# Moving the transposes of the next unit between the two contractions of a step, and their PSUM copy ahead of the squares

## The diff under test

In each step from 1 to 14, TensorE transposes unit n + 1 before the second contraction of unit n - 1 and no longer behind it. In the same steps ScalarE copies these transposes (`fill(n + 1)`) before the squares of unit n and the second sum of unit n - 1. No instruction is added or taken away, and all waits stay as they are.

```diff
@@ scalar engine @@
                 if n >= 1:
                     sum_y(n - 1, 0)
+                if 1 <= n < NU - 1:
+                    fill(n + 1)
                 square(n)
                 if n >= 1:
                     sum_y(n - 1, 1)
-                if 1 <= n < NU - 1:
-                    fill(n + 1)
                 if n >= 2:
                     for l in halves_of(n - 2):
                         sum_prod(n - 2, l)
@@ tensor engine @@
                 if first >= 2:
                     spread_rows(n - 2)
+                if 1 <= first < NU - 1:
+                    transpose(n + 1, 1 - v, r + v)
                 if first >= 1:
                     contract(n - 1, 1 - v, 1)
-                if 1 <= first < NU - 1:
-                    transpose(n + 1, 1 - v, r + v)
                 if isinstance(n, int):
                     tower_step(n)
                 layer_u(n, v)
```

## The program it belongs to

```python
def _L0_rec_ref(x, Ws, bs):              # x: (512, 16, 256)
    xk = x
    outs = []
    for i in range(n_layers):            # 3
        z = jnp.einsum('bfe,bge->bfge', x, xk).reshape(B_, F_ * F_, E_)
        z = jnp.swapaxes(z, 1, 2)
        z = jnp.einsum('bcl,oc->bol', z, Ws[i]) + bs[i][None, :, None]
        z = jax.nn.relu(z)
        z = jnp.sum(z, axis=-1)
        outs.append(z)
        xk = jnp.broadcast_to(z[:, :, None], (B_, F_, E_))
    return jnp.concatenate(outs, axis=1)
e = jnp.stack([tbl_0[ids[:, 0]], ..., tbl_15[ids[:, 15]]], axis=1)
z = _L0_rec_ref(e, L0_rec_Ws, L0_rec_bs)
h = jnp.concatenate([z, dense_ctx], axis=1)
h = jnp.maximum(h @ W_top1 + b_top1, 0.0)
h = jnp.maximum(h @ W_top2 + b_top2, 0.0)
y = h @ W_top3
```

## Where the time went without the edit

| | |
|---|---|
| device time, median of 3 | 172.84 us (172.41 to 173.5) |
| profiled execution, its own time | 172.7 us |
| its span in the profile | 170.9 us |
| granted TensorE clock, mean | 0.98 of full speed |
| busy: TensorE, VectorE, ScalarE, GpSimd | 138.2, 144.9, 126.3, 121.3 us |

### One profiled run, no edit

The page is one execution under the profiler, slowest core; times in us unless marked ns, Lnnn a source line. Parts: engine busy times, 40 slices in busy tenths (PEclk is TensorE's granted clock), DMA queues, the critical chain, the costliest instruction groups (busy, mean ns, idle before and its releaser), DMA issues.

```text
span 170.9 us, 6453 instructions
## 1 busy us (share of the span) xinstructions
PE 138.2 (81%) x2728; PEld 93.3 (55%) x2728; DVE 144.9 (85%) x136; ACT 126.3 (74%) x441; POOL 121.3 (71%) x84
## 2 busy tenths in 40 slices
PE   0045998988787878788878888999898999993985
PEld 0024566746464646464645454857474867663963
DVE  2269986999999999999999999999999978396330
ACT  3020454586979797979797979798999998887261
POOL 1777989898989888888888888888888993000000
PEclk9999999999999999999999999999999999995699
DMA  2343643131313130303030304040404000000000
GB/s 56 90 126 95 183 156 96 35 92 36 92 35 92 33 92 29 94 25 102 17 106 12 111 8 119 2 123 8 118 9 112 14 4 6 4 0 2 4 0 0
DMA packets 5274, 9.98 MB, mean 58 GB/s; under 512 B 2180, under 2 KB 2948, under 8 KB 5253
## 3 DMA queue, kind: packets, MB, share of 16 engines
q0 software_dynamic: 3072, 8.39, 17.2%
q1 hardware_dynamic: 2036, 1.29, 2.7%
q10 hardware_dynamic: 144, 0.00, 0.0%
HBM read 9.68 MB, written 0.00 MB: 57 GB/s over the span
## 4 chain that ended last, share of the span: by engine, by line
PE 44%; DVE 20%; ACT 19%; issue 8%; POOL 4%; DMA 3%; DVEq 1%; ACTq 0%
PE Y L627 24%; DVE PR L311 13%; ACT prod L387 8%; ACT XT L357 7%; PE T L592 5%; DVE prod L503 4%; POOL X L329 4%; PE ZB L648 4%; PE T L688 3%; ACT Y L378 2%; PE Y L633 2%; PE YD L670 2%; DMA X<-in_table,idx 2%; PE YD L688 2%; DMA vocab_sb<-in_vocab 1%
## 5 line engine op out<-in xcount | busy, mean ns | idle before, releaser
L311 DVE TENSOR_TENSOR PR<-T,XT 128x1024 f32<-128x1024 f32 (+2 forms) x72 | 101.1, 1450 | 7.3 <-ACT XT L357 7.3
L627 PE MATMUL Y<-PR,w_sb 128*32 128x272 f32 x1024 | 66.4, 400 | 12.9 <-DVE PR L311 12.5
L329 POOL DMA_INDIRECT X<-in_table,idx x64 | 61.3, 958 | 20.8 <-issue 16.2
L387 ACT ACTIVATE prod<-prod,bias_sb 128x256 f32<-128x256 f32 x122 | 60.1, 496 | 5.0 <-DVE prod L503 5.0
L311 POOL TENSOR_TENSOR PR<-XT 128x2048 f32<-128x2048 f32 (+2 forms) x16 | 59.7, 3740 | 0.3
L627 PEld LDWEIGHTS Y<-PR,w_sb 128*32 128x32 f32 x1024 | 31.2, 111 | 35.8 <-issue 12.5
L503 DVE TENSOR_TENSOR prod<-U,ZB 128x2048 f32<-128x2048 f32 (+1 forms) x18 | 35.6, 1982 | 3.4 <-PE ZB L648 3.3
L378 ACT ACTIVATE Y<-Y,bias 128x136 f32<-128x136 f32 x64 | 21.6, 337 | 14.3 <-PE Y L633 14.3
L592 PE MATMUL T<-ident_sb,X 128*128 128x128 f32 x128 | 21.7, 314 | 12.4 <-DMA X<-in_table,idx 12.4
L357 ACT ACTIVATE XT<-T 128x1024 f32<-128x1024 f32 (+1 forms) x17 | 16.6, 975 | 18.2 <-PE T L592 13.3
L592 PEld LDWEIGHTS T<-ident_sb,X 128*128 128x128 f32 x128 | 17.5, 211 | 14.1 <-issue 10.1
(11 more groups left out here) (48 smaller groups left out, 68.3 us busy)
## 6 DMA issues: line engine op xcount, KB each, us to landing
X<-in_table,idx POOLq DMA_INDIRECT x64, 2.8
w_sb<-in_w SPq DMA_DIRECT2D x1, 512.0 KB, 4.0
w_sb<-in_w SPq DMA_DIRECT2D x1, 224.0 KB, 3.3
sel_sb<-in_sel SPq DMA_DIRECT2D x1, 128.0 KB, 2.8
ident_sb<-in_ident SPq DMA_DIRECT2D x1, 64.0 KB, 1.9
w1l_sb<-in_w1l SPq DMA_DIRECT2D x1, 64.0 KB
w2l_sb<-in_w2l SPq DMA_DIRECT2D x1, 64.0 KB
w_sb<-in_w SPq DMA_DIRECT2D x1, 64.0 KB
```

Of the source, the lines that this page charges most:

```text
L311: return eng.tensor_tensor(pr, x0.broadcast_to(shape), x1.broadcast_to(shape), ALU.mult)
L329: pool.indirect_dma_start(out=X[:, n % NV, g, :], out_offset=None, in_=table, in_offset=bass.IndirectOffsetOnAxis(ap=idx[:, NT * n + g:NT ...
L387: last = act.activation(q, q, ACT.Relu, bias=bias_sb[:, l + 1:l + 2], accum_out=to)
L627: pe.matmul(Y[TR * j:TR * j + TR, h, 0:YC], w0_sb[:, c, :], PR[:, v, h, c, CB * j:CB * (j + 1), :].rearrange("q b s -> q (b s)"), start=c ...
```

## Forecast, written ahead of the run

VectorE (8.5 us a step, no gap) and GpSimd (about 8.65) were taken as full in the middle, TensorE as gapless near the end. The start's gain being lost, 172.84 + 1.5 = 174.3 us, range 172.4 to 175.7.

## Measured

Slower: a run takes 1.3% more time than it did.

The changed kernel took 174.57 us (median of 10 runs, 173.25 to 175.56) against 172.46 us before (10 runs in the same comparison): a ratio of 1.0128, 95% interval 1.009 to 1.0166, slower by 2.1 us. The profiled execution took 175.12 us with a span of 173.3 us, against 172.7 and 170.9 us before: 2.4 us in both.

The account below looks back on a forecast made before the run.

Parts of the forecast that it names:

- GpSimd's gathers keep their times: Middle of the kernel: GpSimd is full with gathers and products, so its gathers keep their times whatever TensorE does.
- The start gains about 2 us, and it is lost: Start, unit 2: about 2 us of VectorE's 2.45 us wait go, but are lost, as gathers are tied to GpSimd.
- In the middle it costs about 0.5 us on TensorE: nothing yet: Middle steps: transposes wait for gathered rows, about 0.5 us on TensorE, which has 1.3 us to spare before VectorE's products.
- The last transposes cost 1.5 us, which go to the end one for one: Last transposes: last gather lands at 133.3; TensorE through at 136.1, before 134.6; 1.5 us go to the end undiminished.
- The rival, that ScalarE's copy ahead of the squares and the second sum makes the loss: From follow-up runs, not the prediction: ScalarE's order makes the loss; 172.5 us with only TensorE's part; no chance given.

## Looking back

### Why the prediction was right

The time after was forecast as 174.3 us, 1.5 us over before, and came out at 174.57, 2.1 us over the 172.46 us of the same comparison. The mechanism held; the loss at the last transposes was put too small, and a cost in the middle was put at nothing that is real but that the end of the full change hides. That 174.3 lies within 0.3 us of 174.57 is in part luck: the loss was larger by 0.6 us than forecast, and the time before was 0.4 us smaller. By the stated chances, too, a change within 1% (0.49) was held a little likelier than the loss of over 1% (0.42) that came.

**The main cause, shown.** TensorE works its queue in order. In the last step with transposes these now stand ahead of the second contraction and wait for the last gathered rows, and that contraction, the tower's matmuls and everything behind them wait with them. With the new order in that one step alone the kernel took 174.36 us, 1.0131 of before, the same as the 1.0128 of the full change. With the new order everywhere but no wait for the gathers it took 171.87 us, 0.9977 of before. The earlier steps add lateness of their own, but it does not add to the total:

```profile
128.64 2.04 PE L627 MATMUL Y<-PR,w_sb 128*32 128x272 f32 x32 [0.63 <-DVE PR L311]
...
134.46 2.77 PE L688 MATMUL YD<-h,w_sb 128*128 128x192 f32 x16
```

```profile
130.08 2.03 PE L627 MATMUL Y<-PR,w_sb 128*32 128x272 f32 x32
...
136.71 2.87 PE L688 MATMUL YD<-h,w_sb 128*128 128x192 f32 x16
```

These are TensorE's first contraction of unit 13 and the start of the tower, before and in the changed kernel. The contraction is 1.44 us late already, and TensorE then stood only 0.67 us for the last gather; the tower is 2.25 us late. With the one step changed, nothing was late at unit 13 (128.54 us), TensorE stood 1.06 us, and the loss was the same. What the waits of the earlier steps would cost with the last step alone put back was not run.

**"GpSimd's gathers keep their times": right.** The last gather starts at 130.32 us in the changed kernel and at 130.48 us before. From its first gather on GpSimd goes from gathers to products and back, 8.65 us a step, with no gap longer than 0.3 us.

**"The start gains about 2 us, and it is lost": right in the outcome, too large in size.** VectorE started on unit 2 at 25.65 us and no longer at 27.25, 1.6 us earlier, as the next to hold it was the second contraction of unit 0 (0.94 us), which releases its buffer; 0.3 us of the 1.6 is the first contraction, which took 2.85 us in this execution and 3.12 before. By the contraction of unit 3 0.9 us were left (42.61 against 43.51). With the move in step 1 alone, whose transposes wait for no gather, the kernel took 171.99 us, 1.0004 of before (0.9978 to 1.003). The traces show two limits on such a lead, both tied to GpSimd. In that kernel the second four of the last transposes stood 0.2 us for the last rows and started at 133.12 us, when these had landed. And without any wait for gathers GpSimd's products of unit 14, which end at about 137.0 us, take it: TensorE stood 0.86 us for them, and 1.07 us of lead at unit 13, against the old order without such waits, became 0.03 us at unit 14.

**"In the middle it costs about 0.5 us on TensorE: nothing yet": wrong as a step, hidden in the total.** The waits were 0 to 1.3 us a step. In the profiled execution TensorE stood for 1.22 us at 80.0 us, and then its granted clock fell. The stretches of the changed kernel (stretch, length, busy us and count of TensorE, weight loads, VectorE, ScalarE, GpSimd, then the granted clock, the share of DMA, GB/s):

```profile
80.00:82.00 2.00, 0.78 (x9) 0.62 (x12) 2.00 (x2) 1.21 (x7) 2.00 (x1) 1.00 0.24 66
82.00:84.00 2.00, 2.00 (x21) 0.96 (x24) 2.00 (x2) 1.91 (x2) 1.84 (x2) 0.54 0.00 0
84.00:86.00 2.00, 2.00 (x40) 0.82 (x36) 1.17 (x3) 0.16 (x2) 1.39 (x3) 0.61 0.25 66
```

At about half speed (1.2 GHz) the contraction took 3.71 us and not 2.04, and VectorE was busy for 1.17 of 2 us. The kernel before has 1.00 in all three stretches and no gap on VectorE. The lead of 0.9 us became a lag of 1.0 us (contraction at 87.37 against 86.33). In the full change this is hidden, since one step alone makes the whole loss; with the last four steps put back to the old order it shows, as 173.08 us or 1.0069 of before. The mean granted clock is known for every run. In that kernel it was 0.97 in five of ten runs and 0.98 in the other five; before, in the same comparison, it was 0.99 in 16 of 24, 0.98 in 7 and 0.97 in one. So a lower clock goes with the longer time. It does not measure the clock's share: this mean also holds the fall to about 0.5 near the end (154 to 166 us) that every trace has, and with the move in step 1 alone it was 0.98 in eight of ten runs at no loss. So the share of the clock in these 0.7% stays open. Nor does the full loss need it: with only TensorE's part of the change there was no fall before 158 us, and the kernel took 175.18 us. The Trainium skill (TensorE: Matmul & The Clock Gate, section "HAM oscillation — how this bites in real kernels") says that waits for DMA between groups of matmuls can throttle the clock, so that the next group starts at the low one. These traces agree in the direction: the clock fell behind a wait of 1.22 us at 82 us here and behind one of 1.37 us at 47 us in the kernel with the old order in the last steps. They differ in the size, as the waits of its example are longer than these. A wait of 1.29 us later in the changed kernel's trace, which ended at 125.47 us, had no fall behind it.

**"The last transposes cost 1.5 us, which go to the end one for one": right in kind, mis-sized.** One for one holds: the contraction of unit 14 moved by 2.35 us and the span by 2.4. The size came out larger for two reasons. The first is the landing. It was put at the median of 2.8 us after the gather's start, 133.3 us. In the changed kernel the last gather started at 130.32 and let the transposes go at 133.87, 3.55 us later; the contraction behind them started at 134.54 and the tower at 136.71, where 136.1 had been worked out. The second is the place of the tower in the time before. It was read as 134.6 us from one execution, in which it starts at 134.46 and whose first contraction was slow (below); in the old order without waits for gathers, where it was not, the tower starts at 133.48. With only the last step changed the landing took 2.8 us and the tower started at 135.77: 1.3 us behind the execution of before that was read, near the 1.5 of the sum, but 2.3 us behind the old order without waits for gathers. The runs side with the larger figure, 1.0131 of before or 2.2 us. How much each reason gave in the unprofiled runs of the changed kernel is open.

**The base.** The profiled execution of before took 172.7 us, but the medians of before in the three comparisons were 172.46, 171.97 and 171.64. Its first contraction of unit 0 took 3.12 us. It took 3.18 us with only the last step changed, 2.04 us in both kernels without waits for gathers, and 2.04 us as well with only TensorE's part of the change; the granted clock before was 1.00 from 19 to 22 us. So its length varies from execution to execution, and what makes it so was not tried. Distances to this one trace are uncertain by about 1 us, and the ratios carry the verdict.

**The rival, that ScalarE's copy ahead of the squares and the second sum makes the loss,** fell: with only TensorE's part of the change the kernel took 175.18 us, 1.0127 of before (4 runs, 1.0045 to 1.0208).

### What to carry to other kernels

Moving an instruction forward in an in-order queue moves its waits forward too, and puts them on everything that it overtakes: before such a move, add landing time to the start of the last transfer it needs, and compare with the new place, in the last steps above all, where there may be no room left. A wait at the start of a pipeline that looks like a gain is worth nothing if another engine, here GpSimd at 8.65 us a step against 8.5 on VectorE, sets the times at the far end. For a transfer at the edge, work the sum with the spread of landings in the late steps and not with the median alone. Here the trace of before has 2.8 to 3.6 us in the step before the last gathers, which puts the loss, as an estimate, at 1.5 to 2.3 us. And read the place that you compare with from more than one execution: here it lay 1.0 us earlier in the old order without waits for gathers than in the one execution that was read.

### What the runs showed of the hardware

The landing of a gather (128 rows of 1 KB) was 2.7 to 2.8 us after its start in most steps, 0.95 us of it its issue on GpSimd. It rose to 3.0 to 3.9 us in several steps after 100 us, in the kernels of both orders, and now and then before (3.4 us at about 78 us in the kernel before). In the last step the two kernels with the new order in all steps have 3.5 and 3.6 us at most, and the four that have it in one step, in the first ten or in none have 2.8 us. That is one profiled execution of each, so whether the order has a part in it is open. The last three gathers of the changed kernel:

```profile
DMA to landing us min/median/max: 2.8/3.1/3.5
```

The Trainium skill (DMA: Bandwidth & Descriptors, section "Anatomy of one DMA — SWDGE (gpsimd) path") puts the fixed cost of a transfer issued by GpSimd at about 2.0 us, nearly independent of its size. The usual landing lies about that figure, 1.85 us from the end of the issue and 2.8 us from its start. The late one does not: the same 128 KB took 2.55 us from the end of the issue and 3.5 from its start. What makes the late gathers slower was not tried.
